# A transformer block with differential attention and picked experts: products with V in a rotating PSUM bank, Wb weighted by ScalarE, residuals through TensorE

## The chip, the cores and the metric

The kernel runs on one core of a Trainium2 chip. The metric is the device time of one execution in microseconds. Three runs of the kernel before took 435.41, 437.03 and 437.92 us, so the median is 437.03 us.

## The reference

```python
x = L0_attn_x                                  # (2, 1024, 128), float32
xn = _layernorm(x, axis=-1)
x = x + _L0_attn_ref(xn, ...) + _L0_ffn_ref(xn, ...)

# attention: 16 subheads of 8 features in 8 pairs, rotary with a scale
probs = softmax(q k^T), shape (b, 8, 2, t, t)
lam = exp(sum(lambda_q1 * lambda_k1)) - exp(sum(lambda_q2 * lambda_k2)) + LAMBDA_INIT
diff = probs[:, :, 0] - lam * probs[:, :, 1]
attn = einsum('bhts,bhsd->bhtd', diff, v)
attn = attn * rsqrt(mean(attn * attn, -1) + 1e-05) * (1.0 - LAMBDA_INIT)
return attn @ Wo.T

# experts: a router picks 3 of 8 zones per batch element, with weights w
z = gelu(x @ Wa[e]) @ Wb[e]
zone_outputs = zone_outputs + z * w[:, e, None, None]
return x + zone_outputs
```

## The kernel before, in words

All is written by hand: each engine has its own list of instructions and waits on semaphores, and each engine works through its list in order. The 2048 tokens are 16 tiles of 128, or 4 chunks of 512 (the width of a PSUM bank).

**Lead-in (to about 36 us).** Layer norm, the projections of Q, K and V with the rotary products, and the router. DVE makes the router's weights `wbc` (line 1005).

**Expert stage (48 units).** Two batch elements with three zones each make six zones of eight units. The loop on PE issues in each unit `first(n + 3)` (three matmuls, lines 1177 to 1179), three max slots, and `second(n)` (lines 1324 to 1326). ACT makes two gelu copies (lines 761, 763), POOL their difference hL (line 559), which `second` needs. A product in split precision takes three matmuls, of high and low parts. Wb of a zone is weighted by `wb_zone` on DVE (line 964, at the third unit of the zone before), copied to wbH on ACT (line 767) and differenced to wbL on POOL (line 530). SP loads the zone after next when that is done (`raw_next`, line 378). `lambdas` (lines 1016 to 1035) makes lambda's scalars on DVE in three parts at units 30, 34 and 38.

**Max slots.** Softmax needs each query's maximum before the exponentials. A max slot is a matmul of scores into one bank (line 1252) that DVE reduces (`reduce_slot`, line 905). There are 512; 148 lie in the lead-in and the expert stage, the rest in the attention steps, three in most of them. Slots take the banks of a ring in turn, `RING` = (4, 5, 7) in the attention stage; `ring_tables` computes which slot had the bank before, and `ring_free` (line 1227) makes PE wait until DVE has read it. Maxima go over POOL and DVE and by DMA of SP into rows of Q.

**Attention stage (128 steps).** Eight groups of heads, two halves of 512 queries each, eight steps of 128 keys in a half. In a step PE issues the next step's scores in two pairs (line 1362), each once ACT has done the exponentials that held the banks (line 795), the step's max slots (two between the pairs, the rest behind the second), and at last the products with V (`probs_v`, line 1399), all of a half into bank `B_PV` = 6. After a half ACT copies that bank out (`evacuate`, line 814), and the next half's first product waits for it:

```python
elif s % TB == 0:
    pe.wait_ge(a_out, s // TB)
```

DVE then turns and inverts the rows (`query_rows`, lines 1047 to 1058), POOL multiplies them (line 610). The last half is done in quarters of 256 queries (line 1390).

**Tail.** `heads_sum` (line 1354) combines the two subheads of each head with lambda's weights, ACT squares (line 804), DVE sums the squares (line 1083), makes roots (`shares_ahead` for three chunks in twelve instructions, lines 1091 to 1098; `shares` for the fourth after a root on ACT, lines 808, 1104, 1106), normalises and turns the rows (lines 1114, 1118), PE multiplies by Wo (`product`, line 1484). The residual (x, x normalised, and the experts' sums, all in X by then) is added to chunks 0 and 1 by POOL (line 650, after a copy by ACT, line 840) and to chunks 2 and 3 by DVE (line 1152). SP stores the chunks (line 470).

## Time and profile before

| what | us |
|---|---|
| median of three runs | 437.03 |
| the profiled execution, its own time | 436.09 |
| its span, first to last instruction | 433.6 |
| PE busy | 414.3 |
| DVE busy | 384.8 |
| ACT busy | 338.5 |
| POOL busy | 141.3 |

Engines: PE is TensorE's matmuls, PEld its weight loads (they overlap with PE), DVE is VectorE, ACT ScalarE, POOL GpSimd, SP the engine that issues most DMAs. A row of a timeline gives the start in us from the start of the span, the duration, the engine, the line of the kernel, the operation, output<-inputs by their names, shapes and the count of merged instructions; in brackets stands how long the engine (or its queue) sat idle before it and which instruction ended that. `ps` is PSUM. Merged instructions overlap a little, so three of 0.68 us can last 1.89.

### The profile page before, as it was taken

Reading aid. Unit: us, or ns where it says so; the run is one execution under the profiler, and the core shown is the slowest. Engines: PE = TensorE matmul, PEld = TensorE weight load, DVE = VectorE, ACT = ScalarE, POOL = GpSimd, SP = SyncE. Lnnn points to the kernel's source line nnn. Section 1 sums busy time; section 2 is a strip of 40 time slices with the busy share of each in tenths; the row PEclk is TensorE's granted clock in tenths of the full one; section 3 lists DMA queues with packets and bytes.
Section 4 is the critical chain, followed back from the end, with each engine's and each line's share of the span. In section 5 each row is a group of like instructions: output and inputs, shape, how many; then the busy total and the mean of one; then the engine's idle time right before and its main releaser. Section 6 shows DMA issues by size and latency. Waiting matters only on the chain.

```text
span 433.6 us, 7697 instructions
## 1 busy us (share of the span) xinstructions
PE 414.3 (96%) x2742; PEld 191.7 (44%) x2742; DVE 384.8 (89%) x743; ACT 338.5 (78%) x450; POOL 141.3 (33%) x172
## 2 busy tenths in 40 slices
PE   8899999999999999999999999999999999999983
PEld 6665556666655333333333333333333333345442
DVE  4995999999998899999999999999999998888476
ACT  3786656655553799899899989989999999889971
POOL 4269999878763500111020110120112201000002
PEclk9999999999998999999999999999999999999998
DMA  9736751400000070020002064000000000000003
GB/s 269 295 87 221 235 210 51 139 9 1 3 0 2 2 245 1 3 97 3 2 2 99 1 130 68 3 2 2 2 4 0 3 0 3 3 2 2 2 2 97
DMA packets 21871, 24.94 MB, mean 58 GB/s; under 512 B 11818, under 2 KB 16106, under 8 KB 21578
## 3 DMA queue, kind: packets, MB, share of 16 engines
q1 hardware_dynamic: 21096, 23.60, 17.8%
q10 hardware_dynamic: 738, 0.86, 0.8%
q8 instruction: 21, 0.34, 0.3%
q14 instruction: 16, 0.13, 0.1%
HBM read 14.49 MB, written 8.65 MB: 53 GB/s over the span
## 4 chain that ended last, share of the span: by engine, by line
PE 71%; DVE 14%; ACT 7%; issue 5%; DMA 1%; POOL 1%; ACTq 0%; POOLq 0%; DVEq 0%
PE ps L1399 21%; PE ps L1362 16%; PE ps L1252 13%; DVE part_max L905 7%; ACT E L795 5%; PE ps L1324 4%; PE ps L1177 3%; PE ps L1179 3%; PE ps L1178 3%; PE ps L1325 2%; PE ps L1326 2%; PE ps L1390 2%; DMA X<-in_x 1%; PE ps L1380 1%; DVE stats L859 1%
## 5 line engine op out<-in xcount | busy, mean ns | idle before, releaser
L905 DVE TENSOR_REDUCE part_max<-ps 128x1 f32<-128x512 f32 x512 | 320.2, 680 | 26.6 <-PE ps L1252 22.4
L795 ACT ACTIVATE E<-ps 128x1024 f32<-128x1024 f32 x256 | 245.3, 1029 | 30.6 <-PE ps L1362 27.2
L1399 PE MATMUL ps<-E,Vg 128*32 128x512 f32 x896 | 119.3, 605 | 0.0
L1252 PE MATMUL ps<-K,Q 32*128 32x512 f32 x384 | 106.9, 466 | 1.1 <-DVE part_max L905 0.4
L1362 PE MATMUL ps<-Q,K 32*128 32x512 f32 x320 | 70.7, 489 | 2.1 <-ACT E L795 1.4
L1362 PEld LDWEIGHTS ps<-Q,K 32*128 32x128 f32 x320 | 28.6, 181 | 82.7 <-ACT E L795 72.3
L559 POOL TENSOR_TENSOR hL<-h,hH 128x512 fp32r<-128x512 f32 x48 | 61.3, 1286 | 11.6 <-ACT hH L763 11.3
L1252 PEld LDWEIGHTS ps<-K,Q 32*128 32x128 f32 x384 | 45.7, 183 | 24.8 <-DVE part_max L905 18.6
L761 ACT ACTIVATE h<-ps 128x512 f32<-128x512 f32 x48 | 28.8, 599 | 32.1 <-PE ps L1179 22.6
L610 POOL TENSOR_TENSOR U<-AT,rsum 128x256 f32<-128x256 f32 x15 | 9.3, 621 | 104.3 <-DVE rsum L1057 104.3
L1252 PE MATMUL ps<-xnL,xnH 32*128 32x512 f32 x128 | 41.9, 453 | 0.9 <-DVE part_max L905 0.7
L1399 PEld LDWEIGHTS ps<-E,Vg 128*32 128x32 f32 x896 | 17.7, 107 | 31.3 <-issue 28.7
L538 POOL CAST neg_max<-neg_f 128x16 fp32r<-128x16 f32 x14 | 3.0, 211 | 85.1 <-DVE neg_f L922 85.1
L1362 PE MATMUL ps<-xnH,xnL 32*128 32x512 f32 x128 | 28.6, 488 | 0.5 <-ACT E L795 0.2
L763 ACT ACTIVATE hH<-ps 128x512 fp32r<-128x512 f32 x48 | 28.7, 598 | 0.0
L1362 PEld LDWEIGHTS ps<-xnH,xnL 32*128 32x128 f32 x128 | 11.5, 181 | 32.9 <-ACT E L795 29.0
L1324 PE MATMUL ps<-hH,wbH 128*128 128x512 f32 x48 | 24.1, 501 | 0.0
L1252 PEld LDWEIGHTS ps<-xnL,xnH 32*128 32x128 f32 x128 | 18.6, 182 | 4.3 <-DVE part_max L905 3.1
L1177 PE MATMUL ps<-xnH,waH 128*128 128x512 f32 x48 | 19.5, 405 | 0.4 <-ACT hH L763 0.4
L1325 PE MATMUL ps<-hH,wbL 128*128 128x512 f32 x48 | 19.2, 400 | 0.0
L1326 PE MATMUL ps<-hL,wbH 128*128 128x512 f32 x48 | 19.2, 400 | 0.0
L1179 PE MATMUL ps<-xnH,waL 128*128 128x512 f32 x48 | 18.9, 393 | 0.0
(166 smaller groups left out, 405.1 us busy)
## 6 DMA issues: line engine op xcount, KB each, us to landing
K<-k_scr SPq DMA_DIRECT2D x5, 512.0 KB, 3.8
Q<-q_scr SPq DMA_DIRECT2D x5, 512.0 KB, 7.1
tab<-in_tables SPq DMA_DIRECT2D x2, 1024.0 KB, 10.0
wa_raw<-in_wa SPq DMA_DIRECT2D x6, 256.0 KB, 2.7
wb_raw<-in_wb SPq DMA_DIRECT2D x6, 256.0 KB, 2.9
Q<-max_turned SPq DMA_DIRECT2D x80, 2.0 KB
X<-in_x SPq DMA_DIRECT2D x2, 512.0 KB, 7.0
k_scr<-V SPq DMA_DIRECT2D x2, 512.0 KB, 10.9
```

What stands on the lines that cost most here:

```text
L559: nc.gpsimd.tensor_tensor(hL[:, n % H_BUFS, :], h[:, n % HF_BUFS, :], hH[:, n % H_BUFS, :], ALU.subtract).then_inc(hl_done, 1)
L761: nc.scalar.activation(h[:, n % HF_BUFS, :], ps[:, 6 + n % 2, :], ACT.Gelu_apprx_tanh).then_inc(h_done, 1)
L763: nc.scalar.activation(hH[:, n % H_BUFS, :], ps[:, 6 + n % 2, :], ACT.Gelu_apprx_tanh).then_inc(gelu_done, 1)
L795: nc.scalar.activation(E[:, par, 2 * jj:2 * jj + 2, :].rearrange("p j t -> p (j t)"), ps[:, 2 * jj:2 * jj + 2, :].rearrange("p j t -> p (j ...
L905: nc.vector.tensor_reduce(part_max[:, tile // FC % 2, j * FC + tile % FC, sh:sh + 1], ps[:, SLOT_BANK[x], :], AX.X, ALU.max).then_inc(slot ...
L1177: mm(o, lh, rh, start=start, stop=False)
L1179: return mm(o, ll, rh, start=False, stop=stop)
L1252: mm(ps[:, SLOT_BANK[x], :], Qs[g % KQ_BUFS][strip(j), tile % TB * P:(tile % TB + 1) * P], Ks[g % KQ_BUFS][strip(j), sh * BANK:(sh + 1) * ...
L1324: mm(ps[:, chunk(n), :], wbH[:, par, f], hH[:, n % H_BUFS, :], start=begin, stop=False, skip_group_check=True)
L1325: mm(ps[:, chunk(n), :], wbL[:, par, f], hH[:, n % H_BUFS, :], start=False, stop=False, skip_group_check=True)
L1362: mm(ps[:, k, :], Ks[buf][rows, st * P:(st + 1) * P], Qs[buf][rows, th * BANK:(th + 1) * BANK], start=True, stop=True).then_inc(st_done[k ...
L1399: last = mm(ps[QUAD * j:QUAD * (j + 1), B_PV, :], Vg[:, par, st, j // 2, :], E[:, s % 2, k, :], start=(st == 0), stop=(st == TB - 1), skip ...
```

## The change

1. The products with V of each half take a bank of the ring: behind the last max slot of the half's first step the ring's least recently used bank goes to the products, and the bank of the half before goes into the ring as the most recently used. The first product waits for the reduction of the slot that had the bank; the first slot in the bank given back waits for the copy of the products (`ring_free`). `PV_BANK` begins and ends with bank 6, so the banks of the tail are as before.
2. ACT weights Wb itself, twice from the raw tile (once as float32, once rounded), at the fifth unit of the zone before; DVE's `wb_zone` goes. POOL waits for both, SP for the second.
3. `lambdas` runs in one piece ahead of the units.
4. `shares_ahead` covers two chunks instead of three; chunk 2 takes the way of chunk 3, with a root on ACT. The order of DVE and ACT in the tail is rearranged.
5. The residual goes through PE: POOL splits X into a high and a low part (nine instructions at steps 101 to 113, into the buffers of Q and K that are no longer used), PE adds them by an identity matrix into the bank of the output product, ahead of it, ACT copies all four chunks out, SP waits for that.

The diff, without declarations, blank lines and the twelve unchanged instructions of `lambdas`:

```diff
+PV_BEHIND = {max_slots(TB * a)[-1]: a for a in range(1, 2 * GROUPS)}
...
+            if (t, k) in PV_BEHIND:
+                users.append((("products", PV_BEHIND[t, k]), RING))
...
-    slots, banks, before, last = {}, [], [], {}
-    for user, ring in users:
+    slots, banks, before, last, held, ring_now = {}, [], [], {}, [(B_PV, None)], RING
+    for at, (user, ring) in enumerate(users):
+        ring = ring_now if ring == RING else ring
+        bank = min(ring, key=lambda b: last.get(b, (-1, None))[0])
+        if user[0] == "products":
+            held.append((bank, last[bank][1]))
+            last[held[-2][0]] = (at, ("products", user[1] - 1))
+            ring_now = tuple(b for b in ring_now if b != bank) + (held[-2][0],)
+            continue
         slots[user] = len(banks)
-        bank = min(ring, key=lambda b: last.get(b, -1))
-        before.append(last.get(bank))
-        last[bank] = len(banks)
+        before.append(last.get(bank, (-1, None))[1])
+        last[bank] = (at, len(banks))
         banks.append(bank)
         if user == (0, GJ - 1):
             last.clear()
-    return slots, banks, before
-SLOT_OF, SLOT_BANK, SLOT_BEFORE = ring_tables()
+    return slots, banks, before, held
+SLOT_OF, SLOT_BANK, SLOT_BEFORE, PV_HELD = ring_tables()
+PV_BANK = [bank for bank, before in PV_HELD]
...
-LAMBDA_AT = (30, 34, 38)
-AHEAD = CHUNKS - 1
+AHEAD = CB
+X_SPLIT_AT = (101, 105, 109, 113)
 ROOT_BITS = 0x5F3759DF
-HEADS_BANK = RING + (0,)
-O_BANK = (1, 2, 3, B_PV)
+HEADS_BANK = tuple(b for b in RING + (B_PV,) if b != PV_BANK[-1]) + (0,)
+O_BANK = (1, 2, 3, PV_BANK[-1])
...
-                sp.wait_ge(wb_done, e + 1)
+                sp.wait_ge(wbh_done, e + 1)
...
-                if c < CB:
-                    sp.wait_ge(added, c + 1)
-                else:
-                    sp.wait_ge(o_added, c - CB + 1)
+                sp.wait_ge(o_done, c + 1)
...
+                pool.wait_ge(wb_done, e + 1)
+                pool.sem_inc(pool_waited, 1)
...
+            def x_parts(c):
+                t = slice(c * BANK, (c + 1) * BANK)
+                if c == 0:
+                    pool.wait_ge(x_done, TILES + CHUNKS)
+                    pool.sem_inc(pool_waited, 1)
+                    pool.wait_ge(st_done[0], 2 * STEPS * KQ_BUFS)
+                    pool.sem_inc(pool_waited, 1)
+                    pool.wait_ge(st_done[1], 2 * STEPS * KQ_BUFS)
+                    nc.gpsimd.tensor_copy(identR[:], ident).then_inc(id_done, 1)
+                nc.gpsimd.tensor_copy(xnH[:, t], chunk_rows(X, c)).then_inc(x_high, 1)
+                pool.wait_ge(x_high, c + 1)
+                nc.gpsimd.tensor_tensor(xnL[:, t], chunk_rows(X, c), xnH[:, t], ALU.subtract).then_inc(x_split, 1)
...
+                if s in X_SPLIT_AT:
+                    x_parts(X_SPLIT_AT.index(s))
...
-            def residual(c):
-                pool.wait_ge(x_done, TILES + CHUNKS)
-                pool.sem_inc(pool_waited, 1)
-                pool.wait_ge(o_done, c + 1)
-                nc.gpsimd.tensor_tensor(chunk_rows(RES, c), chunk_rows(RES, c), chunk_rows(X, c), ALU.add).then_inc(added, 1)
-            residual(0)
-            residual(1)
...
-            def wb_zone_high(e):
-                act.wait_ge(wb_done, e + 1)
-                nc.scalar.activation(wbH[:, e % 2, :], wb_f[:, e % 2, :], ACT.Copy).then_inc(wbh_done, 1)
+            def wb_zone(e):
+                par = e % 2
+                act.wait_ge(raw_in[par], 32 * (e // 2 + 1))
+                if e == 0:
+                    act.wait_ge(wbc_done, 1)
+                if e >= 2:
+                    act.wait_ge(hs_free, H_BUFS + UZ * (e - 1))
+                w = wbc[:, e:e + 1]
+                nc.scalar.activation(wb_f[:, par, :], wb_raw[:, par, :], ACT.Identity, scale=w).then_inc(wb_done, 1)
+                nc.scalar.activation(wbH[:, par, :], wb_raw[:, par, :], ACT.Identity, scale=w).then_inc(wbh_done, 1)
...
-                if n % UZ == 5 and n // UZ + 1 < PICKS:
-                    wb_zone_high(n // UZ + 1)
+                if n % UZ == 4 and n // UZ + 1 < PICKS:
+                    wb_zone(n // UZ + 1)
...
-                nc.scalar.activation(A[:, th, :], ps[:, B_PV, :], ACT.Copy).then_inc(a_out, 1)
+                nc.scalar.activation(A[:, th, :], ps[:, PV_BANK[a], :], ACT.Copy).then_inc(a_out, 1)
...
-            squares(CHUNKS - 1)
-            for c in range(CB):
+            def product_copy(c):
                 act.wait_ge(o_ps, c + 1)
                 nc.scalar.activation(chunk_rows(RES, c), ps[:, O_BANK[c], :], ACT.Copy).then_inc(o_done, 1)
+            roots(AHEAD)
+            squares(CHUNKS - 1)
+            product_copy(0)
             roots(CHUNKS - 1)
+            for c in range(1, CHUNKS):
+                product_copy(c)
...
-            def wb_zone(e):
-                par = e % 2
-                dve.wait_ge(raw_in[par], 32 * (e // 2 + 1))
-                if e >= 2:
-                    dve.wait_ge(hs_free, H_BUFS + UZ * (e - 1))
-                w = wbc[:, e:e + 1]
-                nc.vector.tensor_scalar(wb_f[:, par, :], wb_raw[:, par, :], w, None, ALU.mult).then_inc(wb_done, 1)
...
-            def lambdas(part):
...
+            def lambdas():
                 nl, ab, cc, c2, nlc = (lt[:, k:k + 1] for k in range(5))
-                if part == 0:
-                    dve.wait_ge(lam_exp, 1)
-                    link(nc.vector.scalar_tensor_tensor(nl, lam_e[:, 1:2], LAMBDA_INIT, lam_e[:, 0:1],
-                                                        ALU.subtract, ALU.subtract))
...
+            lambdas()
             for n in range(UNITS):
                 for t, k in lead_slots(n):
                     reduce_slot(t, k)
-                if n % UZ == 2 and n // UZ + 1 < PICKS:
-                    wb_zone(n // UZ + 1)
-                if n in LAMBDA_AT:
-                    lambdas(LAMBDA_AT.index(n))
...
+            quarter_rows(0)
+            shares_ahead()
             square_sums(2)
-            shares_ahead()
-            quarter_rows(0)
             normalise(0)
             turn_rows(0)
             normalise(1)
+            turn_rows(1)
             quarter_rows(1)
-            turn_rows(1)
+            shares(2)
             normalise(2)
+            square_sums(3)
             turn_rows(2)
-            square_sums(3)
             shares(3)
             normalise(3)
             turn_rows(3)
-            def residual(c):
-                dve.wait_ge(x_done, TILES + CHUNKS)
-                dve.wait_ge(o_ps, c + 1)
-                nc.vector.tensor_tensor(chunk_rows(RES, c), ps[:, O_BANK[c], :], chunk_rows(X, c), ALU.add).then_inc(o_added, 1)
-            residual(2)
-            residual(3)
...
+                if isinstance(SLOT_BEFORE[x], tuple):
+                    pe.wait_ge(a_out, SLOT_BEFORE[x][1] + 1)
+                elif SLOT_BEFORE[x] is not None:
                     pe.wait_ge(slot_read, SLOT_BEFORE[x] + 1)
...
+                    pe.wait_ge(a_out, 2 * GROUPS - 1)
...
-                    pe.wait_ge(a_out, s // TB)
+                    pe.wait_ge(slot_read, PV_HELD[s // TB][1] + 1)
                 elif s == ALL_STEPS - QUARTER_STEPS:
                     pe.wait_ge(a_out, 2 * GROUPS)
                 pe.wait_ge(exp_done, 2 * s + 2)
                 if s < QUARTERS_FROM:
-                    probs_v(s % STEPS, s // STEPS % 2)
+                    probs_v(s % STEPS, s // STEPS % 2, PV_BANK[s // TB])
...
+            def residual(c):
+                if c == 0:
+                    pe.wait_ge(id_done, 1)
+                t = slice(c * BANK, (c + 1) * BANK)
+                pe.wait_ge(x_split, c + 1)
+                mm(ps[:, O_BANK[c], :], identR[:], xnH[:, t], start=True, stop=False, skip_group_check=True)
+                mm(ps[:, O_BANK[c], :], identR[:], xnL[:, t], start=False, stop=False, skip_group_check=True)
             def product(c):
                 pe.wait_ge(ant_done, c + 1)
                 for k in range(FC):
                     last = mm(ps[:, O_BANK[c], k * P:(k + 1) * P], AnT[:, (c * FC + k) * P:(c * FC + k + 1) * P],
-                              wo_in[:], start=True, stop=True, skip_group_check=True)
+                              wo_in[:], start=False, stop=k == FC - 1, skip_group_check=True)
                 last.then_inc(o_ps, 1)
             pe.wait_ge(exp_done, 2 * ALL_STEPS)
             heads_sum(3, range(GB - 1))
+            residual(0)
+            residual(1)
+            heads_sum(3, (GB - 1,))
             product(0)
-            heads_sum(3, (GB - 1,))
             product(1)
+            residual(2)
             product(2)
+            pe.wait_ge(a_out, 2 * GROUPS + 1)
+            residual(3)
             product(3)
```

## Rows read from the trace of the kernel before

**Rows 1.** The page's first part: busy us (share of the span), instructions, by engine.
```profile
PE 414.3 (96%) x2742; PEld 191.7 (44%) x2742; DVE 384.8 (89%) x743; ACT 338.5 (78%) x450; POOL 141.3 (33%) x172
```

**Rows 2.** Busy time by stretch: busy us (instructions) by engine, granted clock, DMA.
```profile
40.00:69.00 29.00, 28.79 (x123) 17.29 (x121) 27.60 (x45) 16.88 (x32) 28.76 (x26) 1.00 0.64 215
...
100.00:133.00 33.00, 32.80 (x140) 19.77 (x138) 31.05 (x63) 17.97 (x34) 24.02 (x23) 1.00 0.01 1
...
260.00:300.00 40.00, 39.40 (x286) 14.03 (x285) 37.52 (x68) 36.70 (x41) 4.79 (x12) 1.00 0.13 21
340.00:380.00 40.00, 39.11 (x287) 13.52 (x287) 36.18 (x68) 36.74 (x41) 5.81 (x11) 1.00 0.01 2
```

**Rows 3.** Timeline of a long unit and the next (start, us, engine, line).
```profile
45.59 1.31 DVE L964 TENSOR_SCALAR wb_f<-wb_raw,wbc 128x512 f32<-128x512 f32 x1
45.70 0.19 PEld L1324 LDWEIGHTS ps<-hH,wbH 128*128 128x128 f32 x1 [0.25 <-issue]
...
48.15 0.18 PEld L1252 LDWEIGHTS ps<-K,Q 32*128 32x128 f32 x1 [0.42 <-DVE part_max L905]
48.58 0.19 PEld L1324 LDWEIGHTS ps<-hH,wbH 128*128 128x128 f32 x1 [0.25 <-issue]
...
50.59 0.19 PEld L1324 LDWEIGHTS ps<-hH,wbH 128*128 128x128 f32 x1 [0.24 <-issue]
```

**Rows 4.** Timeline of VectorE: idle in the first units, lambda's last part.
```profile
39.74 0.69 DVE L905 TENSOR_REDUCE part_max<-ps 128x1 f32<-128x512 f32 x1 [4.51 <-PE ps L1252]
...
121.79 0.14 DVE L1031 TENSOR_SCALAR limit<-lt 128x1 f32<-128x1 f32 x1
...
122.66 3.68 DVE L905 TENSOR_REDUCE part_max<-ps 128x1 f32<-128x512 f32 x6
```

**Rows 5.** Timeline of GpSimd and TensorE's weight loads, units 8 to 11.
```profile
52.96 2.55 POOL L559 TENSOR_TENSOR hL<-h,hH 128x512 fp32r<-128x512 f32 x2
...
55.49 0.19 PEld L1177 LDWEIGHTS ps<-xnH,waH 128*128 128x128 f32 x1 [0.30 <-ACT hH L763]
```

**Rows 6.** Line 814 (copy of the products): who waited for it (us, times).
```profile
  PEld ps L1399: 1.9, 6
```

**Rows 7.** Timeline where the eighth half begins: ScalarE, TensorE, VectorE.
```profile
265.31 0.60 ACT L814 ACTIVATE A<-ps 128x512 f32<-128x512 f32 x1
...
265.51 0.58 PE L1252 MATMUL ps<-K,Q 32*128 32x512 f32 x3
266.02 1.06 PE L1399 MATMUL ps<-E,Vg 128*32 128x512 f32 x8
...
267.02 0.76 PE L1252 MATMUL ps<-K,Q 32*128 32x512 f32 x2
...
265.94 1.89 DVE L905 TENSOR_REDUCE part_max<-ps 128x1 f32<-128x512 f32 x3 [0.31 <-PE ps L1252]
...
268.11 0.65 DVE L905 TENSOR_REDUCE part_max<-ps 128x1 f32<-128x512 f32 x1
```

**Rows 8.** Timeline of the tail: VectorE, then GpSimd, ScalarE.
```profile
414.61 0.69 DVE L1083 TENSOR_REDUCE ss<-V 128x32 f32<-128x512 f32 x1 [1.91 <-ACT V L804]
...
418.76 0.32 DVE L1098 SCALAR_TENSOR_TENSOR sd<-ss,limit,rms 128x96 f32<-128x96 f32 x1
...
420.05 0.68 DVE L1111 SCALAR_TENSOR_TENSOR An<-ps,sd 128x512 f32<-128x512 f32 x1
...
421.98 0.42 DVE L1065 STREAM_TRANSPOSE AT<-A 128x256 f32<-128x256 f32 x1
...
426.25 1.15 DVE L1106 SCALAR_TENSOR_TENSOR sd<-ss,limit,sd 128x32 f32<-128x32 f32 x1
...
430.19 0.69 DVE L1152 TENSOR_TENSOR XN<-ps,X 128x512 f32<-128x512 f32 x1 [0.74 <-PE ps L1484]
...
424.86 2.49 POOL L650 TENSOR_TENSOR XN<-XN,X 128x512 f32<-128x512 f32 x2 [17.47 <-ACT XN L840]
...
419.75 0.37 ACT L820 ACTIVATE A<-ps 128x256 f32<-128x256 f32 x1
```

More of the change, by code:

```diff
@@ L227, in build @@
             ("X", [P, TILES, P], F32), ("cst", [P, C_END], F32), ("wo_in", [P, P], F32),
[L228 removed]
+            ("grow", [P, TILES], F32), ("identR", [P, P], F32R), ("XN", [P, TILES, P], F32),
             ("V", [P, GROUPS * TB * 2 * QUAD], F32),
@@ L300, in build @@
         grow_done, x_done = sem("grow_done"), sem("x_done")
-        zb_done, z_in, added = sem("zb_done"), sem("z_in"), sem("added")
+        zb_done, z_in, id_done, x_high, x_split = (
+            sem("zb_done"), sem("z_in"), sem("id_done"), sem("x_high"), sem("x_split"))
         wh_done, w_split = sem("wh_done"), sem("w_split")
@@ L772, in sums_copy @@
                 nc.scalar.activation(zT[:, c * BANK:(c + 1) * BANK], ps[:, c, :], ACT.Copy).then_inc(z_out, 1)
-            wb_zone_high(0)
+            wb_zone(0)
             strip_evacuate(2)
@@ L819, in evacuate_quarter @@
                 cols = slice(q * QB, (q + 1) * QB)
-                nc.scalar.activation(A[:, 1, cols], ps[:, B_PV, cols], ACT.Copy).then_inc(a_out, 1)
+                nc.scalar.activation(A[:, 1, cols], ps[:, PV_BANK[-1], cols], ACT.Copy).then_inc(a_out, 1)
             exps(0, 0, (0,))
@@ L1010, in _ @@
             rotary(4)
-            wb_zone(0)
             reduce_slot(0, 2)
@@ new lines, in lambdas @@
+                dve.wait_ge(lam_exp, 1)
+                link(nc.vector.scalar_tensor_tensor(nl, lam_e[:, 1:2], LAMBDA_INIT, lam_e[:, 0:1],
+                                                    ALU.subtract, ALU.subtract))
+                link(nc.vector.tensor_scalar(ab, nl, -1.0, None, ALU.mult))
+                link(nc.vector.tensor_tensor(ab, ab, nl, ALU.max))
+                link(nc.vector.tensor_scalar(ab, ab, 1.0, None, ALU.add))
+                link(nc.vector.reciprocal(cc, ab))
+                link(nc.vector.tensor_scalar(cc, cc, LAMBDA_RANGE, 1.0, ALU.mult, ALU.min))
@@ new lines, in lambdas @@
+                link(nc.vector.tensor_tensor(c2, cc, cc, ALU.mult))
+                link(nc.vector.tensor_scalar(epsc[:], c2, EPS, SQRT_LEAST, ALU.mult, ALU.max))
+                link(nc.vector.tensor_scalar(limit[:], c2, FLT_MAX, None, ALU.mult))
+                link(nc.vector.tensor_tensor(nlc, nl, cc, ALU.mult))
+                link(nc.vector.tensor_scalar(comb[:], cst[:, C_E0:C_E0 + 2 * QUAD], cc, None, ALU.mult))
+                nc.vector.scalar_tensor_tensor(comb[:], cst[:, C_E1:C_E1 + 2 * QUAD], nlc, comb[:],
+                                               ALU.mult, ALU.add).then_inc(comb_done, 1)
@@ L1227, in ring_free @@
             def ring_free(x):
-                if SLOT_BEFORE[x] is not None:
+                if isinstance(SLOT_BEFORE[x], tuple):
+                    pe.wait_ge(a_out, SLOT_BEFORE[x][1] + 1)
+                elif SLOT_BEFORE[x] is not None:
                     pe.wait_ge(slot_read, SLOT_BEFORE[x] + 1)
@@ L1389, in quarter_v @@
                         j = PLACE[k]
-                        last = mm(ps[QUAD * j:QUAD * (j + 1), B_PV, q % 2 * QB:(q % 2 + 1) * QB], Vg[:, par, st, j // 2, :],
+                        last = mm(ps[QUAD * j:QUAD * (j + 1), PV_BANK[n // TB], q % 2 * QB:(q % 2 + 1) * QB], Vg[:, par, st, j // 2, :],
                                   E[:, n % 2, k, u * QB:(u + 1) * QB], start=(st == 0), stop=(st == TB - 1),
@@ L1393, in quarter_v, with probs_v @@
                 last.then_inc(e_free, 1)
-            def probs_v(s, par):
+            def probs_v(s, par, bank):
                 st = s % TB
@@ L1398, in probs_v @@
                     j = PLACE[k]
-                    last = mm(ps[QUAD * j:QUAD * (j + 1), B_PV, :], Vg[:, par, st, j // 2, :], E[:, s % 2, k, :],
+                    last = mm(ps[QUAD * j:QUAD * (j + 1), bank, :], Vg[:, par, st, j // 2, :], E[:, s % 2, k, :],
                               start=(st == 0), stop=(st == TB - 1), skip_group_check=True)
```

27 lines of the change are left out of this document (6 added, 21 removed).

## The prediction

> **What bounds the kernel now.** I read the page first: TensorE is busy 96% of the span, VectorE 89%, ScalarE 78% [rows 1]. Such shares hide the stages, so the second view is the busy time by stretch [rows 2]. Three stages matter. In the expert stage (about 37 to 134 us, 48 units) TensorE works nearly all the time and VectorE more than nine tenths of it; GpSimd is full until 69 us (28.76 of 29 us) and has air later (24.02 of 33). In the attention stage (143 to 414 us, 128 steps) three engines are close to full: in 260 to 300 us TensorE 39.40 of 40, VectorE 37.52, ScalarE 36.70. No single one is the bound; each is near enough that a wait may or may not cost. In the tail (after the last exponential, 418 us) VectorE works alone on a chain.
>
> The third view is the order of time at the places that the diff touches. In the expert stage each unit is marked by TensorE's weight load of line 1324. From 48.58 to 50.59 a unit takes 2.01 us; the one before took 2.88, from 45.70 [rows 3]. In it the load of a max slot (line 1252) waits for VectorE, and VectorE had just spent 1.31 us on weighting Wb (line 964). Of the 48 units five are long like that: 2.88, 2.68, 2.63, 2.94 and 2.50 us, an excess of 3.53 us over 2.02. Behind four stands a wb_zone or a part of lambda's chain on VectorE, and behind one (2.94) both. Four instructions of lambda last from 121.79 to 122.66 [rows 4]. The ring gives TensorE three slots of lead, some 1.9 us of VectorE's work, and a delay beyond the slack of about 0.2 us a unit is paid.
>
> **Wb to ScalarE, lambda moved ahead: 3.0 us gained.** VectorE loses six tensor_scalar (one hidden in the lead-in) and, from the unit loop, twelve small instructions. Lambda's twelve, at 0.87 us for four, take 2.6 us at the new place, where VectorE now sits idle 4.51 us before 39.74 [rows 4]: they cost nothing, and would cost up to 2.6 if that gap closed. ScalarE does two activations of about 0.6 to 0.7 us a zone instead of one that waited for VectorE; it is busy 17.97 of 33 us there [rows 2]. SP's next raw loads now wait for ScalarE's second copy; that comes within a microsecond of where VectorE's result came, with some 14 units until the zone is used. GpSimd's wbL waits for both and stands one unit later in the order, so nothing queues behind it.
>
> What is late next? In the first 16 units it is GpSimd. At 55.49 TensorE already waits for a gelu, and that gelu started right after the first of two hL of GpSimd at 52.96 [rows 5]. So the first long unit's 0.86 comes back as GpSimd allows: I take 0.3 of it (bounds 0 and 0.86), and the whole of the others, since GpSimd idles from 69 us on: 0.3 + 0.66 + 0.61 + 0.92 + 0.48 = 3.0, with bounds 2.0 and 3.5.
>
> The Trainium skill's page "Perfetto Trace Analysis", section "Optimizing Scalar/DVE Operations", holds that a VectorE performance mode makes such an operation faster there than on ScalarE, and allows the move when VectorE is saturated. By its first half the change would lose here; the trace has both sides, 1.31 us on VectorE beside a GpSimd instruction and a VectorE that is the late one, so I keep 3.0. It is the fourth rival below.
>
> **The bank of the products: 1.7 us lost.** Before, the first product of a half waits until ScalarE has copied the previous half out of bank 6. The view of waits puts 1.9 us in six waits on that [rows 6]: it is the most that its removal can give. But the label flatters it. Where the eighth half begins, the copy runs 265.31 to 265.91, and the product starts at 266.02, about as far behind its last slot as in other steps [rows 7]. Now the product takes the ring's oldest bank, and that bank holds a max slot made in the same step. It must be reduced first. VectorE starts the three slots of the step at 265.94 and ends the first at 266.62; the product moves from 266.02 to about 266.7. So the wait removed is replaced by a longer one. The same reading (end of the reduction of the bank taken, plus 0.08 us as from the copy's end to the product) at the other starts gives delays of 0.1 to 0.7 us at 13 of the 15, none at the last two, 4.4 us together.
>
> Does the delay reach the end? Behind the product in TensorE's queue stand the next scores and slots, 1.0 us later; ScalarE waits for the scores and VectorE for the slots. VectorE has two more slots and a transpose of A to do, until 268.11 without idle [rows 7]; the next slot, now made at 267.02, would be made at 267.7 and ready 0.43 us later (as the reduction at 265.94, which waited for it, follows the slots of 265.51), at 268.13. VectorE loses 0.02 us there. Done so for every half, VectorE loses 0 to 0.4 us, 1.7 in sum. ScalarE loses the delay nearly in full, but with 36.70 of 40 us busy it has about 1.4 us of air in a half of 17 us, and TensorE anyway waits for it after the copy. VectorE has the least air, so I take its sum, 1.7, with bounds of 1.9 gained and 4.4 lost. For the next two slots the ring is one bank short; by then the products' 1.0 us has passed, so that costs at most 0.2 us a half and stands in the bounds. The bank left to the ring is used third and is copied out by then.
>
> **The end: 2.7 us gained.** Now VectorE idles 1.91 us up to 414.61 for the third sum of squares, then computes 12 instructions for three chunks from 415.3 to 419.1, and the second quarter's rows start at 421.98 and are done at about 422.9 [rows 8]. The new order fills the idle time from 412.70: first quarter 0.9, shares of two chunks 3.4 (a third fewer elements; between 2.5 and 3.8), sum of squares 0.7, two times normalise and turn 2.65 (four instructions like that of 420.05, each 0.66 behind the other), second quarter 0.95: 8.6 us, so 421.3 instead of 422.9, 1.6 us earlier. ScalarE's copy of that quarter, from 419.75, is not later than that. The remaining chain, last heads, squares, sum, turn, shares, normalise, turn, product, is as long as before with three differences. Chunk 2 gets its own root and two instructions (0.6 us), covered by the wait for the squares of chunk 3. The instruction of line 1106 took 1.15 us for 32 elements while GpSimd's residual additions ran [rows 8]; the like one of line 1098 took 0.32 for 96 with GpSimd idle. The additions are gone, so I take 0.25 and gain 0.9. ScalarE's copy of product 0 now stands ahead of the last root: 0.3 us at worst. At the end a copy of ScalarE of 0.6 us replaces the addition of 0.69 us at 430.19, and the output DMA of 2.7 us stays. 1.6 + 0.9 + 0.2 is 2.7; bounds 1.2, if line 1106 stays long in both its uses, and 3.2.
>
> The Trainium skill's page "SBUF — State Buffer", section "Who interferes with whom", states that a VectorE instruction with two SBUF inputs is blocked for the whole of a GpSimd instruction that reads SBUF. By it line 1106 was such a victim and the end gains 2.7; were the 1.15 us its own, 1.2.
>
> Residuals: eight matmuls over 512 columns; a unit of 2.01 us holds nine of that width, so 0.22 us each, 1.8 us; four run while TensorE waits for the second quarter and four while it waits for turned rows: nothing. If the rows came earlier they would cost up to 0.9. GpSimd's nine new instructions fall in steps 99 to 112, where it is busy 5.81 of 40 us [rows 2], and no half's maximum passes it directly behind one: nothing. Output DMAs start earlier but the last one decides.
>
> **Sum.** -3.0 + 1.7 - 2.7 = -4.0 us on the profiled execution's 436.09 us (its span 433.6 and 2.5 around): 432.1 us. That execution stands 0.94 under the median of the three runs, 437.03; the range allows for it.
>
> **Rivals.** First, the swap pays: the six waits go and VectorE happens to be ahead, 1.9 gained instead of 1.7 lost, 436.09 - 3.0 - 2.7 - 1.9 = 428.5. For it speaks the view of waits, against it the reduction that ends after the product's start in 13 halves. Chance 0.13. Second, the change does not free the products at all and every delay passes through ScalarE in full: 4.4 lost, 434.8, within the noise. For it: ScalarE's exponentials follow each other without idle after the copy. Against: its air in the other seven steps. Chance 0.17. Third, slower: the short ring. After each of 14 starts two slots find the ring with two banks; if VectorE is behind by more than the product's 1.0 us, TensorE and VectorE then take turns and each half loses a reduction of 0.6 us, 8.4 us, 436.09 - 5.7 + 8.4 = 438.8. It decides from 0.41 us a half on, where the 5.7 us are gone. Against it: two reductions of 0.6 end about when the product does. Chance 0.10. Fourth, ScalarE's added activation lies on the path: 0.7 us in five zones, 3.5, so the expert stage gives nothing and loses 0.5: 435.6. Against: its idle time. Chance 0.05.
>
> **How the numbers follow.** The forecast keeps 0.55, and its own range is 430 to 433.9. 0.5% (2.2 us) is about what a measurement of this kernel can tell from no change. Forecast and first rival are faster: 0.68; second and fourth are the same: 0.22; slower 0.10. The range goes from 428.5 to 436.0: it leaves out the third rival and the lowest end.
>
> **What would show it.** Right: units all at 2.0 to 2.2 us, none of 2.5; the first product of a half waiting for a reduction of line 905 and no longer for the copy; line 1106 under 0.4 us; the time from the last exponential to the end shorter by 2 us or more; attention steps 0 to 2 us longer in all. Wrong: long units that remain with another releaser, an attention stage that changes by more than 4 us either way, or a tail that waits for ScalarE.

## The result, and the profile after

The changed kernel takes 434.1 us (median of 20 runs, 432.07 to 435.91) beside 435.74 us (median of 20) for the kernel before: a ratio of 0.9968, interval 0.9954 to 0.9982. A second set of twelve runs gave 0.9951 (0.9928 to 0.9975). So the change gains 1.4 and 2.1 us by the ratios, 1.6 and 2.4 by the medians, where 4.0 were forecast. It is real and less than 0.5%, the case "the same" of the forecast. 434.1 lies inside the range given, and just above the forecast's own range of 430 to 433.9.

The stages, from the two profiled executions. A stage is marked by the weight load of the expert stage's second product (its units) and by the first matmul of each attention step's product:

| us | before | after | difference | forecast |
|---|---|---|---|---|
| start to first unit | 39.64 | 41.24 | +1.60 | 0 |
| first to last unit | 101.77 | 97.63 | -4.14 | -3.0 |
| last unit to first step's product | 4.91 | 4.90 | 0 | 0 |
| first to last step's product | 272.06 | 274.98 | +2.92 | +1.7 |
| last step's product to the end | 15.23 | 12.43 | -2.80 | -2.7 |
| span | 433.6 | 431.2 | -2.4 | -4.0 |

The first part of the page, after (as [rows 1]; busy us, share of the span, instructions):
```profile
PE 411.8 (96%) x2750; PEld 191.1 (44%) x2750; DVE 381.3 (88%) x737; ACT 345.0 (80%) x459; POOL 145.9 (34%) x179
```
The shares say nothing of a gain or a loss; TensorE is at 96% as before. The busy time by stretch, as [rows 2], with one stretch of the lead-in more. Columns: stretch, its length, then busy us (instructions) of TensorE, its weight loads, VectorE, ScalarE and GpSimd, the granted clock (1.00 is full speed), DMA share, GB/s:
```profile
28.00:32.00 4.00, 4.00 (x14) 3.11 (x15) 3.52 (x7) 2.31 (x6) 3.08 (x3) 0.61 0.81 240
...
40.00:69.00 29.00, 28.73 (x126) 16.99 (x127) 25.12 (x41) 18.82 (x35) 28.71 (x26) 1.00 0.65 217
100.00:133.00 33.00, 32.95 (x146) 19.64 (x144) 31.05 (x53) 20.14 (x36) 24.82 (x24) 1.00 0.01 1
260.00:300.00 40.00, 37.73 (x276) 13.20 (x279) 37.34 (x67) 36.62 (x41) 4.79 (x12) 1.00 0.09 15
```
From 40 to 69 us VectorE sheds 2.5 us and ScalarE takes on 1.9: that is Wb. From 260 to 300 us TensorE is busy 37.73 us where it was 39.40: new idle time, and that is the bank. The first row explains the late first unit: TensorE's granted clock is 0.61 over these 4 us, so for most of them it ran at 1.2 GHz instead of 2.4 (called a half-clock stretch below), and 14 matmuls stand where the kernel before has 25. In before's trace such a stretch lies elsewhere, in units 45 and 46:
```profile
136.00:140.00 4.00, 3.80 (x10) 2.17 (x10) 2.90 (x5) 0.00 (x0) 0.00 (x0) 0.57 0.03 4
```
By their weight loads units 45 and 46 took 3.15 and 3.84 us there, and 2.70 and 3.13 after. So the +1.60 in the first line of the table and some 1.15 of the 4.14 in the second are put down to the clock, and the two differ by 0.45. What is left of the second line is 2.99 beside the forecast's 3.0, in these two executions; the experiments below price the part at 2.2 to 2.3.

**Units**, weight loads of TensorE (as [rows 3]; the old line 1324 is now 1339):
```profile
47.31 0.19 PEld L1339 LDWEIGHTS ps<-hH,wbH 128*128 128x128 f32 x1 [0.24 <-issue]
...
49.33 0.19 PEld L1339 LDWEIGHTS ps<-hH,wbH 128*128 128x128 f32 x1 [0.24 <-issue]
...
51.34 0.19 PEld L1339 LDWEIGHTS ps<-hH,wbH 128*128 128x128 f32 x1 [0.24 <-issue]
...
54.42 0.19 PEld L1189 LDWEIGHTS ps<-xnH,waH 128*128 128x128 f32 x1 [0.52 <-ACT hH L785]
```
Units of 2.02 and 2.01 us where one of 2.88 stood, and the four other long ones are gone too. Units 6 and 7 now take 2.38 and 2.48: there TensorE waits for a gelu (the last row), and ScalarE's gelu had waited 1.39 us for GpSimd's hL, up to 53.28. The two stand 0.82 us above 2.02, so nearly all of the first long unit's 0.86 is lost again. The five excesses, 3.53, less 0.82 make 2.7; the other 0.3 of the 2.99 lies in small differences of the other units.

**The start of the eighth half** (as [rows 7]; old lines 814, 1252, 1399 and 905 are now 844, 1267, 1415 and 940), ScalarE, TensorE, VectorE:
```profile
263.53 0.60 ACT L844 ACTIVATE A<-ps 128x512 f32<-128x512 f32 x1
...
266.47 1.94 ACT L825 ACTIVATE E<-ps 128x1024 f32<-128x1024 f32 x2 [0.51 <-PE ps L1378]
```
```profile
263.73 0.56 PE L1267 MATMUL ps<-K,Q 32*128 32x512 f32 x3
264.91 1.06 PE L1415 MATMUL ps<-E,Vg 128*32 128x512 f32 x8 [0.61 <-DVE part_max L940]
```
```profile
264.16 1.89 DVE L940 TENSOR_REDUCE part_max<-ps 128x1 f32<-128x512 f32 x3 [0.31 <-PE ps L1267]
265.96 0.43 DVE L1073 STREAM_TRANSPOSE AT<-A 128x256 f32<-128x256 f32 x1
266.50 0.69 DVE L940 TENSOR_REDUCE part_max<-ps 128x1 f32<-128x512 f32 x1
```
The copy is over at 264.13, but the product waits for the first of VectorE's three reductions, that of 264.16, and starts at 264.91, 0.78 us behind the copy's end instead of 0.11. Behind it the scores are late and ScalarE, which had no gap there, idles 0.51 us; VectorE idles 0.11 us up to 266.50, where the forecast had 0.02.

**The end** (as [rows 8]; VectorE, old lines 1065 and 1106 now 1084 and 1125, then ScalarE's last copy in place of line 1152's addition):
```profile
420.58 0.40 DVE L1084 STREAM_TRANSPOSE AT<-A 128x256 f32<-128x256 f32 x1
...
421.85 0.25 DVE L1125 SCALAR_TENSOR_TENSOR sd<-ss,limit,sd 128x32 f32<-128x32 f32 x1
...
424.87 0.25 DVE L1125 SCALAR_TENSOR_TENSOR sd<-ss,limit,sd 128x32 f32<-128x32 f32 x1
```
```profile
427.85 0.60 ACT L869 ACTIVATE XN<-ps 128x512 f32<-128x512 f32 x1 [1.35 <-PE ps L1509]
```
The second quarter's rows start 1.88 us behind the last exponential, 3.65 before; the instruction that took 1.15 us (up to 427.40, while the second of GpSimd's two additions lasted to 427.35) takes 0.25 both times; a copy of 0.60 us ends the chain.

### The profile page after: what moved, and what is told of

It is laid out like the page before. It is cut to its first block, busy times and chain, and to the rows that moved or that the text cites. A ratio compares the mean times of both kernels' runs of the same rounds, so it can differ in the third digit from the quotient of the medians.

```text
span 431.2 us, 7729 instructions
## 1 busy us (share of the span) xinstructions
PE 411.8 (96%) x2750; PEld 191.1 (44%) x2750; DVE 381.3 (88%) x737; ACT 345.0 (80%) x459; POOL 145.9 (34%) x179
## 4 chain that ended last, share of the span: by engine, by line
PE 77%; DVE 7%; ACT 6%; issue 5%; POOL 3%; DMA 1%; ACTq 0%; POOLq 0%
PE ps L1415 24%; PE ps L1378 18%; PE ps L1267 13%; DVE part_max L940 4%; PE ps L1339 4%; ACT E L825 3%; PE ps L1189 3%; PE ps L1191 3%; PE ps L1190 3%; PE ps L1406 3%; PE ps L1340 2%; PE ps L1341 2%; PE ps L1396 2%; POOL hL L575 1%; DMA X<-in_x 1%
## 5 line engine op out<-in xcount | busy, mean ns | idle before, releaser
L1267 PE MATMUL ps<-K,Q 32*128 32x512 f32 x384 | 102.6, 463 | 1.2 <-DVE part_max L940 1.1
L1378 PE MATMUL ps<-Q,K 32*128 32x512 f32 x320 | 71.8, 489 | 1.6 <-ACT E L825 1.2
L1267 PEld LDWEIGHTS ps<-K,Q 32*128 32x128 f32 x384 | 44.1, 182 | 23.5 <-DVE part_max L940 18.4
L1267 PE MATMUL ps<-xnL,xnH 32*128 32x512 f32 x128 | 41.8, 453 | 1.0 <-DVE part_max L940 1.0
L785 ACT ACTIVATE hH<-ps 128x512 fp32r<-128x512 f32 x48 | 28.7, 598 | 0.0
```

Of the source, the lines that this page charges most:

```text
L785: nc.scalar.activation(hH[:, n % H_BUFS, :], ps[:, 6 + n % 2, :], ACT.Gelu_apprx_tanh).then_inc(gelu_done, 1)
L1267: mm(ps[:, SLOT_BANK[x], :], Qs[g % KQ_BUFS][strip(j), tile % TB * P:(tile % TB + 1) * P], Ks[g % KQ_BUFS][strip(j), sh * BANK:(sh + 1) * ...
L1378: mm(ps[:, k, :], Ks[buf][rows, st * P:(st + 1) * P], Qs[buf][rows, th * BANK:(th + 1) * BANK], start=True, stop=True).then_inc(st_done[k ...
```

## The experiments

Twelve experiments, all timed beside the kernel before, so ratios are to it. The stage columns are of the profiled execution; "lowest span" is the shortest time from first to last instruction among all runs of the kernel.

| run | median us | ratio (interval) | lowest span | units | attention | to the end |
|---|---|---|---|---|---|---|
| kernel before | 434.9 to 435.7 | 1 | 432.1 | 101.77 | 272.06 | 15.23 |
| changed | 434.1 | 0.9968 (0.9954 to 0.9982) | 430.3 | 97.63 | 274.98 | 12.43 |
| products in bank 6 again | 430.65 | 0.9889 (0.9856 to 0.9922) | 427.3 | 101.16 | 272.01 | 12.44 |
| bank alone | 438.32 | 1.0073 (1.0048 to 1.0098) | 435.1 | 100.62 | 274.90 | 15.24 |
| end alone | 431.69 | 0.9932 (0.9902 to 0.9961) | 429.5 | 100.85 | 271.98 | 12.44 |
| Wb and lambda alone | 434.51 | 0.9972 (0.9952 to 0.9992) | 430.9 | 100.97 | 272.02 | 15.24 |
| lambda alone | 435.37 | 1.0005 (0.9985 to 1.0025) | 431.8 | 101.33 | 272.07 | 15.26 |
| Wb alone | 435.34 | 1.0003 (0.9981 to 1.0025) | 431.7 | 101.68 | 272.01 | 15.24 |
| bank a step earlier | 432.81 | 0.9936 (0.9911 to 0.9960) | 429.6 | 100.01 | 273.99 | 12.43 |
| lambda spread | 430.41 | 0.9882 (0.9854 to 0.9909) | 427.5 | 98.57 | 272.08 | 12.44 |
| copy from elsewhere | 435.55 | 0.9997 (0.9975 to 1.0018) | 432.4 | 100.68 | 272.22 | 16.16 |
| short ring alone | 435.55 | 0.9996 (0.9975 to 1.0018) | 432.5 | 101.71 | 272.09 | 15.24 |
| wait alone | 439.64 | 1.0089 (1.0060 to 1.0119) | 437.1 | 100.63 | 276.11 | 16.17 |
| changed, again | 433.22 | 0.9951 (0.9928 to 0.9975) | 430.2 | 97.69 | 275.00 | 12.44 |

The attention column is the steadiest measure here: it is 272.0 to 272.2 us in every kernel that neither moves the products nor adds a wait to them. (The last column's 16.2 belongs to two executions whose granted clock halved before the last product.)

**The parts apart.** Products in bank 6 again:
```diff
-PV_BEHIND = {max_slots(TB * a)[-1]: a for a in range(1, 2 * GROUPS)}
+PV_BEHIND = {}
...
-PV_BANK = [bank for bank, before in PV_HELD]
+PV_BANK = [B_PV] * (2 * GROUPS)
...
-                    pe.wait_ge(slot_read, PV_HELD[s // TB][1] + 1)
+                    pe.wait_ge(a_out, s // TB)
```


> The changed kernel with one part undone: the products stay in bank 6 and the ring keeps its three banks. Theory A (the product's wait for the reduction of a fresh slot costs 2.9 us over the attention stage): that stage (first to last step's product) comes back from 274.98 to about 272.0 us, the first product of a half again starts behind the copy, and the time is 2.5 to 3.3 us below the changed kernel's, about 431 us beside 434. Rival B (the 2.9 us come from the new phase of the stage, from GpSimd's new splits of X or from the clock, and not from the bank): the attention stage stays at 274 to 275 us and the time within 0.8 us of the changed kernel's. The forecast's own size for it was 1.7 us.

The attention stage is back at 272.01 us and the kernel is 4.5 us faster than the one before, 3.0 below the changed one by the lowest spans (427.3 and 430.3). The bank's part alone, put into the kernel before:

> The kernel before with this part alone: the products take a bank of the ring and leave theirs to it. Theory A: 2.5 to 3.3 us slower than the kernel before, about 438.5 us beside 435.7, all of it between the first and the last step's product, spread as up to 0.7 us over the halves whose first product waits for a reduction; expert stage and tail unchanged. Rival B: within 0.8 us of the kernel before.

It costs 3.0 us by the lowest spans, 3.2 by the medians, 2.84 in the attention stage. Theory A holds in both, rival B falls. The end alone (the new order of VectorE, the residual's matmuls, the copies, GpSimd's splits):

> The kernel before with the end alone rearranged (order of VectorE's chain, the residual as matmuls, ScalarE's copies out, GpSimd's splits of X in steps 101 to 113). Theory A: last step's product to the end 12.4 us instead of 15.2, the attention stage unchanged at 272 us, 2.5 to 3.0 us faster than the kernel before. Rival B (GpSimd's splits cost the attention stage something): the tail gains 2.8 us but the attention stage loses 0.5 to 2.9 us of it, most of it in the halves of steps 96 to 119, so 0 to 2.3 us faster.

As theory A had it: the end shorter by 2.8 us, the attention stage untouched, so the splits cost nothing. The expert stage's part alone:

> The kernel before with the expert stage's part alone: Wb weighted twice by ScalarE, lambda's chain ahead of the units. Theory A: first to last unit 97.6 to 98.8 us instead of 101.8 (3.0 us from the long units, the rest only where a half-clock stretch falls elsewhere), attention and tail unchanged, 2.5 to 3.5 us faster than the kernel before. Rival (ScalarE's added activation or GpSimd takes the gain back, and what the changed kernel showed there was the clock): 0 to 1.5 us faster.

Theory A misses: the medians gain only 0.6 us (1.2 by the ratio) and the units last 100.97 us. That is in the rival's range, but the trace points elsewhere: unit 0, where TensorE waits for VectorE, took 3.78 us, and unit 1, where its clock falls, 3.40. From the timeline of this kernel, the four longest instructions of lambda's chain on VectorE, each with two tensor inputs (the rest of it takes 0.15 to 0.56 each):
```profile
35.22 1.02 DVE L1022 TENSOR_TENSOR lt<-lt 128x1 f32<-128x1 f32 x1
...
36.85 1.14 DVE L1026 TENSOR_TENSOR lt<-lt 128x1 f32<-128x1 f32 x1
...
38.40 1.25 DVE L1029 TENSOR_TENSOR lt<-lt 128x1 f32<-128x1 f32 x1
...
40.28 1.36 DVE L1031 SCALAR_TENSOR_TENSOR comb<-cst,lt,comb 128x64 f32<-128x64 f32 x1
```
and GpSimd at the same time:
```profile
34.94 1.28 POOL L532 TENSOR_TENSOR wbL<-wb_f,wbH 128x512 fp32r<-128x512 f32 x1
36.69 1.28 POOL L561 TENSOR_TENSOR hL<-h,hH 128x512 fp32r<-128x512 f32 x1 [0.47 <-ACT hH L765]
38.35 1.29 POOL L561 TENSOR_TENSOR hL<-h,hH 128x512 fp32r<-128x512 f32 x1 [0.38 <-ACT hH L765]
...
40.27 1.29 POOL L492 TENSOR_TENSOR waL<-wa_raw,waH 128x512 fp32r<-128x512 f32 x1
```
Each of the four ends with a GpSimd instruction: 36.24 with 36.22, 37.99 with 37.97, 39.65 with 39.64, 41.64 with 41.56. The chain lasts from 34.69 to 41.64, 6.95 us instead of the forecast's 2.6, and outlasts the gap that was to hide it. TensorE then waits, and its clock falls (timeline, then busy time by stretch, columns as above):
```profile
42.30 1.10 PE L1246 MATMUL ps<-K,Q 32*128 32x512 f32 x2 [0.68 <-DVE part_max L915]
```
```profile
40.00:44.00 4.00, 3.22 (x11) 1.75 (x10) 3.96 (x7) 1.94 (x5) 3.92 (x5) 0.95 0.65 229
44.00:48.00 4.00, 4.00 (x13) 2.44 (x13) 2.40 (x5) 2.27 (x4) 4.00 (x5) 0.63 0.62 203
```

**Wb and lambda apart.** A third theory, C, was stated on that: the stretched chain, partly by way of the clock, hides the gain. First lambda's chain moved by itself (`lambdas()` ahead of the units, Wb left on VectorE), then Wb by itself (ScalarE's `wb_zone`, lambda's three parts left in units 30, 34 and 38):

> The kernel before with lambda's chain alone moved ahead of the units (VectorE still weights Wb). In the run with Wb and lambda moved together the chain took 6.9 us (34.69 to 41.64) instead of 2.6, because its two-input instructions took 1.0 to 1.4 us each beside GpSimd, and TensorE then waited 0.68 us for VectorE at 41.6. Theory C (that stretched chain is the loss that hides the gain of the expert stage, partly by way of the clock): the same here: a chain of 5 to 7 us, a wait of TensorE of 0.5 us or more in the first two units, and no gain: between 0.5 us faster and 2 us slower than the kernel before, though the unit at 30 and 38 lose their excess (0.9 us in all). Rival (the chain lies in idle time as the forecast had it, and the loss was Wb's): 0.5 to 1.5 us faster.

> The kernel before with Wb alone moved to ScalarE, lambda's chain in units 30, 34 and 38 as before. Theory C: no wait of TensorE for VectorE in units 0 to 2, the long units 3, 11 and 31 gone and 35 shortened, 35 and 39 still 2.5 us: 1.8 to 2.6 us faster than the kernel before, more than with lambda moved too (0.6). Rival (ScalarE's added activations delay the start or the gelu): 0 to 1 us faster.

The first came out as theory C had it: a chain of 6.6 us, TensorE waiting 0.66 us at 41.8, units 0 and 1 at 3.77 and 3.28 with a half-clock stretch from 43.8 us on, no gain. The second was a miss for C: no gain either. Units 3 and 11 lost their excess, but units 6 and 7 were long (2.39 and 2.50, as in the changed kernel), and an instruction of lambda's second part now fell beside GpSimd in its old place, on VectorE and GpSimd:
```profile
112.25 1.30 DVE L1028 TENSOR_TENSOR lt<-lt 128x1 f32<-128x1 f32 x1
```
```profile
112.23 1.30 POOL L532 TENSOR_TENSOR wbL<-wb_f,wbH 128x512 fp32r<-128x512 f32 x1
```
It took 0.16 us in the kernel before; units 31, 35 and 39 stayed at 2.65, 3.64 (TensorE idle 0.54 us at 114.0, half clock from 115.9) and 2.50. So each alone leaves long units that the other takes away, and pays at a place of its own. By the lowest spans they bring 1.2 us together and 0.3 and 0.4 alone. These runs differ in their clock, though: at the same granted clock it is 2.3 together (430.9 against 433.2 at 0.993) and, alone, 1.1 for lambda (431.8 against 432.9 at 0.992; most runs of that group differ by less) and 0.4 for Wb (431.7 against 432.1 at 0.997). Why the two bring more together was not taken apart further. Last, the first experiment's kernel with lambda's twelve instructions given out one to a unit from unit 20 on:
```diff
+LAMBDA_FROM = 20
...
-            lambdas()
+            lambdas = lambda_links()
             for n in range(UNITS):
                 for t, k in lead_slots(n):
                     reduce_slot(t, k)
+                if n >= LAMBDA_FROM:
+                    next(lambdas, None)
```


> The changed kernel with the products in bank 6 and the ring of three banks (as in the first experiment), and lambda's twelve instructions given out one to a unit from unit 20 on. Theory C: units 0 to 2 without a wait for VectorE, none of units 20 to 31 above 2.3 us, so 0.7 to 2 us below the first experiment: 428.5 to 430 us. Rival (lambda ahead costs nothing): 430 to 431.5 us, as the first experiment, or more where units 20 to 31 stretch.

Units 20 to 32 stay short (the worst is 2.31), yet the time is that of the first experiment within either's interval, and the lowest spans, both at a granted clock of 1.000, are 427.5 and 427.3. Here the rival was right: lambda ahead of the units costs nothing that can be measured. A likely reason, not tested by itself, is that a chain which delays units 0 to 2 gives GpSimd the time that it otherwise takes in units 6 and 7: these were not long in the four traces with the delay. Spreading has a price too: in the traces with a half-clock stretch near 29 us the units last 97.63 and 97.69 with the chain ahead (the changed kernel, twice) and 98.57 with it spread.

**What in the bank's part costs.** Three things go with it: a wait for the copy removed, a wait for a reduction added, and a ring that is short for two slots. Each by itself, in the kernel before. The wait removed, with nothing in its place:
```diff
-                nc.scalar.activation(A[:, th, :], ps[:, B_PV, :], ACT.Copy).then_inc(a_out, 1)
+                nc.scalar.activation(A[:, th, :], tab[:, 0, 0:BANK], ACT.Copy).then_inc(a_out, 1)
...
-                elif s % TB == 0:
-                    pe.wait_ge(a_out, s // TB)
```


> The kernel before without the wait that the change removes: ScalarE copies a table of the same size from SBUF in place of the products of 15 halves (so their sums are left out), and the first product of a half waits for no copy. It prices the wait at its most. The forecast's reading (the label flatters the wait: the product starts about as far behind its last slot as in other steps): 0 to 0.6 us faster than the kernel before, attention stage 271.5 to 272.1 us. Rival (the 1.9 us in six waits are real): 1.5 to 2 us faster, attention stage about 270.2 us.

0.9997, and the attention stage at 272.22: the wait that the change removes was worth nothing, though the view of waits had 1.9 us in six on it [rows 6]. The short ring alone:
```diff
+            if (t, k) in PV_BEHIND:
+                users.append((("skip", PV_BEHIND[t, k]), RING))
...
+        bank = min(ring, key=lambda b: turn.get(b, -1))
+        turn[bank] = at
+        if user[0] == "skip":
+            continue
```


> The kernel before, products in bank 6 and behind the copy as ever, but at each of the 15 starts the ring passes over its oldest bank once, so that two slots follow with two banks: the short ring by itself, without the product's wait for a reduction. The swap costs 2.9 us over the attention stage. Theory A (the product's wait is the cost, the short ring hides behind it): 0 to 0.6 us slower than the kernel before. Rival C (the short ring is the cost): 1.5 to 3 us slower.

0.9996 and 272.09 us: rival C is out. The added wait alone:
```diff
                 elif s % TB == 0:
                     pe.wait_ge(a_out, s // TB)
+                    pe.wait_ge(slot_read, SLOT_OF[max_slots(s)[-1]] - (1 if s == 13 * TB else 2) + 1)
```


> The kernel before with one wait added and nothing else: the first product of a half waits for the copy, as ever, and also for the reduction of the slot whose bank the changed kernel gives it. Theory A: starts of the halves 4.4 us later in sum, attention stage 274 to 275 us, 2 to 3 us slower than the kernel before. Rival C: 0 to 1 us slower.

3.9 to 4.1 us slower, 276.11 us in the attention stage: the added wait makes the whole loss, and more than theory A's 2 to 3. The same start in its trace, TensorE and VectorE:
```profile
267.10 1.06 PE L1399 MATMUL ps<-E,Vg 128*32 128x512 f32 x8 [0.65 <-issue]
```
```profile
266.30 1.89 DVE L905 TENSOR_REDUCE part_max<-ps 128x1 f32<-128x512 f32 x3 [0.31 <-PE ps L1252]
```
The starts are 5.9 us later in sum over the halves; in the changed kernel, which waits for the reduction but not for the copy, 4.4. What makes the difference was not separated. The first reduction of three ends near 266.99 here and 264.85 in the changed kernel, the product follows 0.11 and 0.06 us behind. Last, the changed kernel with the bank reserved one step earlier, so that the reduction is a step old:
```diff
-PV_BEHIND = {max_slots(TB * a)[-1]: a for a in range(1, 2 * GROUPS)}
+PV_BEHIND = {max_slots(TB * a - 1)[-1]: a for a in range(1, 2 * GROUPS)}
```


> The changed kernel with the products' bank reserved one step earlier, so that the reduction it waits for is a step old; the ring is short for as long or longer, and the slot that takes the old bank waits for the copy in its stead. Theory A (the product's wait for the fresh reduction is the cost): the starts of the halves no longer wait for a reduction of line 940 and half or more of the 2.9 us returns: attention stage 272 to 273.5 us. Rival (the ring short of a bank is the cost, by way of slots that wait for VectorE or for the copy): the attention stage stays at 274.5 us or more.

Between the two: 273.99 us, so 1.0 of the 2.9 returns, and no matmul of the products waits for a reduction. The starts are still 3.9 us late in sum: the wait has moved on. Where the tenth half begins, ScalarE's copy, and TensorE's last slot and product:
```profile
299.14 0.60 ACT L844 ACTIVATE A<-ps 128x512 f32<-128x512 f32 x1
```
```profile
299.80 0.50 PE L1267 MATMUL ps<-K,Q 32*128 32x512 f32 x1
300.23 1.07 PE L1415 MATMUL ps<-E,Vg 128*32 128x512 f32 x8
```
The step's last slot takes the bank that the products leave, comes behind the copy's end (299.74), and the product stands behind that slot in the queue.

**The changed kernel again.**

> The changed kernel once more, beside these three: for the time against the kernel before on this chip (0.9954 to 0.9982 so far) and for a second trace of the start of the expert stage. In the first one a half-clock stretch at 28.9 us delayed lambda's chain past a busy GpSimd, and it took 3.4 us. Theory C (the chain beside GpSimd takes 7 us): where no such stretch falls there, the chain takes 5 us or more, from about 34.7 us on, and TensorE waits some 0.7 us for VectorE behind the first unit, as in four of the experiments. Rival: 3.4 us again and no wait.

The time repeats. Of the rest nothing can be said: the trace again has a half-clock stretch at 28.7 us, and again a chain of 3.4 us. What the start looks like in the changed kernel without one was not seen.

## Why the prediction missed

**The step that failed is the price of the bank, +1.7.** Its reading of the place was right: the product waits for a reduction made in the same step, at 13 of 15 starts and not at the last two, 4.4 us in sum forecast and 4.4 measured by the products' starts against the last product of the half before. The copy's wait was worth nothing, as the forecast argued against the label. The short ring cost nothing, against the third rival. What was mis-sized is how much of the delay reaches the end: 2.9 us (3.0 by the lowest spans), not 1.7. The wrong step is "VectorE has the least air, so I take its sum". The forecast followed each delay into VectorE's next reduction and stopped there. But its own row of 260 to 300 us leaves TensorE, which makes the late start, 0.6 us of air in 40 where VectorE has 2.5 [rows 2]. The same view from the last product of the first half to that of the fifteenth, before and after:
```profile
160.59:400.89 240.30, 235.97 (x1777) 86.77 (x1776) 225.39 (x408) 220.19 (x239) 28.99 (x65) 1.00 0.09 22
158.03:401.24 243.21, 235.60 (x1777) 86.82 (x1776) 226.05 (x408) 221.21 (x239) 36.54 (x74) 1.00 0.08 22
```
TensorE idles 4.33 us there before and 7.61 after. So of the 4.4 us that it loses at the starts it makes up 1.1 elsewhere; 3.3 stay, less 0.4 by which its busy time is shorter: 2.9. This is read from the traces; no run changed TensorE's air alone. One product later the sum of the delays is down to 1.8, but at the product after that it is 3.5 again, so the next product alone flatters the recovery. At the eighth half, where the forecast had 0.02, 0.67 at the start leaves 0.21 at the half's last product. VectorE's and ScalarE's idle times grew as well, by 2.3 and 1.9 us, but with the same work in a longer stage they must; which engine hands a delay on within a half was not separated.

**The expert stage, -3.0, came to -2.2 to -2.3**: 427.3 against 429.5 us with and without it (first and third experiment, lowest spans), and 430.9 against 433.2 by itself (fourth, at the same clock). That the two profiled executions show 2.99 is luck in part: the five excesses went, but the first one's return was near its bound of 0, not 0.3. A second step was wrong in it, the size of lambda's twelve instructions: priced at 2.6 us from rows at 121.79, where the instructions shown ran free, they were put beside a full GpSimd [rows 2] and took 6.6 to 7 us in four of the traces, where TensorE waited for them. Whether that makes the missing 0.7 is not shown, as the kernel with lambda spread was no faster. The Trainium skill's page "SBUF — State Buffer", section "Who interferes with whom", has the rule, a VectorE instruction with two SBUF inputs against a GpSimd instruction that reads SBUF. The four that end with GpSimd's bear it out, and the forecast had used it for the end and not here. The Trainium skill's page "Perfetto Trace Analysis", section "Optimizing Scalar/DVE Operations", allows the move to ScalarE where VectorE is saturated. Here two activations of 0.72 us a zone replaced 0.51 to 1.31 us on VectorE and a copy of 0.63 on ScalarE, and the stage gained; the fourth rival did not come.

**The end, -2.7, came to -2.8** by the trace, and 2.6 by the lowest spans: 1.8 from the second quarter's earlier rows and 0.9 from the instruction of 1.15 us that takes 0.25.

**What no step had is the clock.** The runs of the kernel before fall into groups of spans near 432.2, 433.4 and 435.0 us, with granted clocks of 0.996, 0.992 and 0.988; the changed kernel's into 430.6, 432.1 and 433.1 with 1.000, 0.995 and 0.992. In the traces the number of half-clock stretches before the last product makes the step; the two kernels' figures differ by 0.004 because the kernel before still runs for some 3 us after a fall behind its last product (at 430.1 in its trace). Of the 24 runs of the kernel before beside the first four experiments 10 were in the lowest group and 6 in the highest, of the changed kernel's first 20 only 5 and 8, and of Wb and lambda alone none in the lowest and 9 of 12 in the highest. So that part's gain is 2.3 us between runs of the same clock (430.9 and 433.2 at 0.993) and 0.6 between medians. The three parts add up: +3.0 - 2.6 - 2.3 = -1.9, measured -1.8 (lowest spans, 430.3 against 432.1).

The forecast's chances had put 0.22 on no change that can be told and 0.68 on faster. The second rival (every delay passes, 434.8) came nearest in time, but not by its mechanism: 2.9 of the 4.4 passed, and the smaller gain of the expert stage and the clock made up the rest.

## What to carry over

A wait that a view of waits names may be worth nothing: ask what the instruction would wait for next, and remove the wait alone, even if that kernel leaves some results out, before building a mechanism around it. Here undoing one part of the change gives a kernel 1.1% faster than the one before instead of 0.3%. A delay at a place where three engines are close to full should be priced by the one with the least idle time, which here was TensorE and not VectorE, and so nearer to its full size. Before moving small instructions into a gap, price them by what runs on the other engines in that gap, and look at the clock before reading a median difference of 1 us.

## What was not expected of the hardware

VectorE's two-input instructions of 128x1 elements took 0.15 to 0.18 us free and 0.96 to 1.30 us beside GpSimd, so that a chain of twelve took 6.6 to 7.0 us; in the kernel before its three parts take 2.4 together. In four traces TensorE idled 0.66 to 0.68 us behind that chain, and its clock stood at 1.2 GHz from 43.6 to 45.0 us on; an idle of 0.54 us at 114.0 us was followed by the same, while one of 0.53 to 0.55 us near 26.4 us was in all of the traces and was followed by a fall near 29 us in only three. The groups of spans stand 1.0 to 1.6 us apart, so a half-clock stretch costs about as much as the forecast's error in the bank's term.
